# Attention of the first Swin block turned round: values stationary, row sums on VectorE, second normalisation on GpSimd

**Profiler page.** The page is one execution under the profiler, slowest core; times in us unless marked ns, Lnnn a source line. Parts: engine busy times, 40 slices in busy tenths (PEclk is TensorE's granted clock), DMA queues, the critical chain, the costliest instruction groups (busy, mean ns, idle before and its releaser), DMA issues.

```text
span 483.3 us, 15674 instructions; the slowest of 8 cores (478.6 to 483.3 us)
## 1 busy us (share of the span) xinstructions
PE 451.7 (93%) x6451; PEld 316.0 (65%) x6451; DVE 353.3 (73%) x1252; ACT 313.1 (65%) x538; POOL 287.0 (59%) x413
## 2 busy tenths in 40 slices
PE   6789999999997999898988988999999999999986
PEld 4366677767675676544343466777777777777764
DVE  7878777897749877224543899888888888888851
ACT  1367777778775777463352366777777777778851
POOL 5558688755545642145094469777777777766320
PEclk9899999999999999899999999999999999999997
DMA  6414800000000000034061000000000000000000
GB/s 137 131 13 89 176 6 3 1 3 1 1 3 3 1 3 2 1 91 120 5 171 37 1 3 1 15 14 16 14 14 16 14 15 14 15 14 17 14 14 25
DMA packets 15322, 14.93 MB, mean 31 GB/s; under 512 B 10160, under 2 KB 14036, under 8 KB 14932
## 3 DMA queue, kind: packets, MB, share of 16 engines
q1 hardware_dynamic: 11884, 11.08, 9.2%
q0 software_dynamic: 1536, 2.50, 2.1%
q10 hardware_dynamic: 1832, 0.37, 0.5%
HBM read 6.38 MB, written 2.41 MB: 18 GB/s over the span
## 4 chain that ended last, share of the span: by engine, by line
PE 78%; DVE 11%; POOL 4%; issue 3%; ACT 1%; DMA 1%; ACTq 0%; POOLq 0%; DVEq 0%
PE bank L567 15%; PE bank L577 11%; PE bank L522 6%; PE bank L425 6%; PE bank L512 6%; PE bank L499 5%; PE bank L487 4%; PE bank L543 4%; PE bank L470 4%; PE bank L477 4%; PE bank L1585 3%; PE bank L534 2%; PE bank L1185 2%; POOL last_rstd L772 1%; PE bank L1415 1%
## 5 line engine op out<-in xcount | busy, mean ns | idle before, releaser
L780 POOL TENSOR_TENSOR first_prob<-first_prob,first_row_max 128x512 f32<-128x512 f32 (+1 forms) x39 | 38.7, 993 | 41.5 <-DVE first_row_max L934 41.2
L780 POOL TENSOR_TENSOR last_prob<-last_prob,last_row_max 128x392 f32<-128x392 f32 x48 | 40.7, 851 | 23.4 <-DVE last_row_max L934 23.4
L772 POOL TENSOR_TENSOR last_rstd<-last_moments,minus_half 98x8 f32<-98x8 f32 (+1 forms) x19 | 27.7, 1457 | 36.9 <-DVE last_moments L880 36.9
L567 PE MATMUL bank<-last_xn_t,last_w 128*128 128x392 f32 x96 | 43.1, 539 | 1.2 <-ACT last_xn_t L673 1.2
L772 POOL TENSOR_TENSOR first_rstd<-first_moments,minus_half 128x8 f32<-128x8 f32 (+2 forms) x17 | 22.2, 1308 | 34.9 <-DVE first_moments L880 34.9
L567 PE MATMUL bank<-first_xn_t,first_w 128*128 128x512 f32 (+1 forms) x78 | 40.3, 608 | 1.0 <-ACT first_xn_t L673 1.0
L803 POOL TENSOR_SCALAR last_xn<-last_x_all,last_moments,last_rstd 98x96 f32<-98x96 f32 x56 | 39.9, 722 | 1.5
L1686 POOL DMA_DIRECT2D conv_down<-conv_front x48 | 23.7, 503 | 27.0 <-ACT conv_front L1210 26.8
L577 PE MATMUL bank<-last_w,last_hid_t 128*98 128x96 f32 x384 | 37.4, 254 | 0.0
L577 PEld LDWEIGHTS bank<-last_w,last_hid_t 128*98 128x98 f32 x384 | 35.2, 169 | 2.2 <-issue 0.7
L724 ACT ACT_TABLE_LOAD x27 | 34.6, 1283 | 0.5
(11 more groups left out here) (225 smaller groups left out, 1177.4 us busy)
## 6 DMA issues: line engine op xcount, KB each, us to landing
conv_down<-conv_front SPq DMA_DIRECT2D x48, 50.8 KB, 2.5
conv_down<-conv_front POOLq DMA_DIRECT2D x48, 50.8 KB, 2.2
conv_w_hyper<-L_Wh SPq DMA_DIRECT2D x2, 1188.0 KB, 11.3
y<-last_y SPq DMA_DIRECT2D x16, 147.0 KB
first_x_all<-x SPq DMA_DIRECT2D x1, 1392.0 KB, 8.0
first_x_all<-x SPq DMA_DIRECT2D x1, 768.0 KB, 6.6
first_w<-L_w ACTq DMA_DIRECT2D x2, 144.0 KB
last_w<-L_w SPq DMA_DIRECT2D x2, 144.0 KB
```

The costliest lines, as they stand in the source:

```text
L567: pe.matmul(by_token(h_bank[i], n), w1[:, i * P:(i + 1) * P], xn2_t[:, 0:n, :, :], start=True, stop=True).then_inc(h_done, 1)
L772: last = pool.tensor_tensor(rstd[:, norms, 0:n], moments[:, 5, norms, 0:n], minus_half[0:TOKENS, norms, 0:n], ALU.pow)
L780: pool.tensor_tensor(logits, logits, row_max[:, s, 0:2 * n].unsqueeze(2).to_broadcast([P, 2 * n, N]), ALU.subtract).then_inc(sub_done, 1)
```

**Timings so far.**

| what | measured |
|---|---|
| median of 3 runs | 485.27 us (484.13 to 486.1) |
| the profiled execution | 485.33 us, span of its slowest core 483.3 us |
| chain that ended last | PE 78%, DVE 11%, POOL 4%, issue 3% |
| share of the span that each is busy | PE 93%, DVE 73%, ACT 65%, POOL 59% |
| first block, 25 to 160 us, busy of 135 us | PE 128.78, DVE 105.07, ACT 98.11, POOL 89.33 us |
| granted TensorE clock, 25 to 160 us | 1.00 |
| the same stretch, 120 to 125 us, busy of 5 us | PE 5.00, DVE 2.94, ACT 2.64, POOL 4.43 us |
| clearing for the layers that follow, on POOL in steps 3 and 4 (L1108, L1109) | 2,898 ns and 770 ns in each |

**Task.**

```python
xn = _ln(x, norm1_gamma, norm1_beta)          # rolled by -SHIFT, cut into windows
qkv = xw @ qkv_w + qkv_b                      # 6 heads of 16 channels
attn = jnp.einsum('bhnd,bhmd->bhnm', q * scale, k) + bias   # + mask of shifted windows
attn = jax.nn.softmax(attn, axis=-1)
out = jnp.einsum('bhnm,bhmd->bhnd', attn, v).transpose(0, 2, 1, 3).reshape(Bn, N, DIM)
x1 = shortcut + (out @ proj_w + proj_b)       # merged and rolled back
h = _ln(x1, norm2_gamma, norm2_beta)
h = jax.nn.gelu(h @ mlp_w1 + mlp_b1, approximate=False)
return x1 + (h @ mlp_w2 + mlp_b2)
```

**Modification.** In the first block (`TURNED`), the values of two heads (128 keys of both heads by 32 channels) are the stationary operand and the transposed probabilities (64 columns) pass by. The output has channels on partitions, in three groups of 32, without the columns of ones. The softmax sums are taken by VectorE from the probabilities in SBUF (`sum_rows`), inverted there, spread over the 16 channels of each head by ScalarE (`spread_inverse`), transposed by TensorE in place of the attention's result, and copied to SBUF by ScalarE (`inv_t_copy`); VectorE multiplies the two (`scale_turned`). On TensorE the three transposes of probabilities stand together ahead of the query, and the transpose for the attention ahead of the scores. The second normalisation moves from VectorE to GpSimd, ahead of the first normalisation of quad `k+2`. The second block stays as it was.

```diff
--- before.py
+++ after.py
@@ -266,10 +266,11 @@
         self.xn2_t, self.att_t = (sb(f"{s}_t", [P, TILES, 2, N]) for s in ("xn2", "att"))
         self.q_t = sb("q_t", [C, TILES, 2, SLOT])
         self.k_t = sb("k_t", [C, 2, TILES, 2, N])
-        self.v_pair = [sb(f"v_pair{i}", [P, TILES, 2, SLOTS, 2 * HEAD_DIM + 2]) for i in range(2)]
+        self.v_pair = [sb(f"v_pair{i}", [P, TILES, 2, SLOTS, 2 * HEAD_DIM + (2 if from_image else 0)]) for i in range(2)]
         self.prob = [sb(f"prob{i}", [P, TILES, 2, SLOT]) for i in range(SLOTS)]
         self.row_max = sb("row_max", [P, SLOTS, TILES * 2])
         self.prob_t = [sb(f"prob_t{i}", [P, TILES, 2, SLOT]) for i in range(SLOTS)]
+        self.row_sum = None if from_image else sb("row_sum", [P, SLOTS, TILES, 2])
         self.inv_sum = sb("inv_sum", [P, TILES, HEADS])
         self.att = sb("att", [P, TILES, C])
         self.hid_t = sb("hid_t", [P, HIDDEN // P, TILES, 2, N])
@@ -313,6 +314,7 @@
     EARLY = 2
     UPPER_PLACED = 9
     FULL = N == SLOT
+    TURNED = x_in is not None
     ROWS = SLOT + N
     from_image, to_image = x_in is None, y_out is None
 
@@ -359,6 +361,8 @@
     def by_channel(ps):
         return ps[:, 0:TILES * C].rearrange("p (t c) -> p t c", t=TILES)
 
+    turned_ps = o_bank[0:C, :].rearrange("c (t w n) -> c t w n", t=TILES, w=2)
+    inv_ps = att_bank[0:C, :].rearrange("c (t w n) -> c t w n", t=TILES, w=2)
     scores = [s[:, :].rearrange("p (t e n) -> p t e n", t=TILES, e=2) for s in s_bank]
     out_ps = o_bank[:, 0:TILES * SLOTS * (2 * HEAD_DIM + 2)].rearrange(
         "p (t h d) -> p t h d", t=TILES, h=HEADS)
@@ -384,6 +388,8 @@
     max_done, sub_done, exp_done = sem("max_done"), sem("sub_done"), sem("exp_done")
     pt_done, pt_copied, av_done = sem("pt_done"), sem("pt_copied"), sem("av_done")
     inv_done, att_done = sem("inv_done"), sem("att_done")
+    if TURNED:
+        sums_taken, inv_t_copied = sem("sums_taken"), sem("inv_t_copied")
     att_t_done, att_t_copied = sem("att_t_done"), sem("att_t_copied")
     proj_done, x1_done = sem("proj_done"), sem("x1_done")
     xn2_done = sem("xn2_done")
@@ -524,8 +530,23 @@
                                      start=True, stop=True)
             last.then_inc(av_done, 1)
 
+        def weigh_turned(j):
+            pe.wait_ge(pt_copied, SLOTS * (j + 1))
+            pe.wait_ge(v_copied, j + 1)
+            if j > 0:
+                pe.wait_ge(att_t_copied, j)
+            for t in range(shape.tiles(j)):
+                for img in range(2):
+                    for s in range(SLOTS):
+                        heads = slice(2 * HEAD_DIM * s, 2 * HEAD_DIM * (s + 1))
+                        last = pe.matmul(turned_ps[heads, t, img, :], v_pair[j % 2][:, t, img, s, :],
+                                         prob_t[s][:, t, img, 0:N], start=True, stop=True)
+            last.then_inc(av_done, 1)
+
         def att_transposed(j):
             pe.wait_ge(att_done, j + 1)
+            if TURNED and j > 0:
+                pe.wait_ge(inv_t_copied, j)
             if j == MASKS_AT + 1:
                 later.wait_for_masks(pe)
             if from_image:
@@ -604,6 +625,9 @@
                 later.blocks_on_pe(pe, banks[0])
             if here:
                 attend(k, 0)
+            if here and TURNED:
+                attend(k, 1)
+                attend(k, 2)
             if k == -1:
                 before.wait_for_units(pe, GROUP + 2)
             if after:
@@ -618,13 +642,17 @@
                 before.sums(pe, 1)
             if k == -1 and from_image:
                 xn1_transposed(k + 2)
-            if here:
+            if here and TURNED:
+                weigh_turned(k)
+            elif here:
                 attend(k, 1)
                 attend(k, 2)
                 for s in range(SLOTS):
                     weigh(k, s)
             if prev:
                 xn2_transposed(k - 1)
+            if here and TURNED:
+                att_transposed(k)
             if k == QUADS and to_image:
                 pe.wait_ge(y_placed, UPPER_PLACED)
                 later.relu_on_pe(pe, banks[6], 0)
@@ -640,7 +668,7 @@
                 pe.matmul(o_bank[:, :], ones[:, 0:P], ones[:, :], start=True, stop=True)
             if prev:
                 hidden(k - 1, 0)
-            if here:
+            if here and not TURNED:
                 att_transposed(k)
             if prev:
                 hidden(k - 1, 1)
@@ -713,6 +741,22 @@
             act.wait_ge(att_t_done, j + 1)
             copy(att_t[0:C, 0:n], by_slot(att_bank, n)[0:C, :, :, 0:N]).then_inc(att_t_copied, 1)
 
+        def spread_inverse(j):
+            n = shape.tiles(j)
+            act.wait_ge(inv_done, j + 1)
+            if j > 0:
+                act.wait_ge(att_t_done, j)
+            copy(att[:, 0:n, :].rearrange("p t (h d) -> p (t h) d", d=HEAD_DIM),
+                 inv_sum[:, 0:n, :].rearrange("p t h -> p (t h)").unsqueeze(2).to_broadcast([P, n * HEADS, HEAD_DIM])
+                 ).then_inc(att_done, 1)
+
+        def inv_t_copy(j):
+            n = shape.tiles(j)
+            act.wait_ge(att_t_done, j + 1)
+            if j > 0:
+                act.wait_ge(proj_done, j)
+            copy(att_t[0:C, 0:n], inv_ps[:, 0:n]).then_inc(inv_t_copied, 1)
+
         def xn2_t_copy(j):
             n = shape.tiles(j)
             act.wait_ge(xn2_t_done, j + 1)
@@ -730,13 +774,17 @@
                     before.take_sum(act, i)
             if after:
                 query_copy(k + 1)
+            if here and TURNED:
+                spread_inverse(k)
             if prev:
                 xn2_t_copy(k - 1)
+            if here and TURNED:
+                inv_t_copy(k)
             if k == QUADS:
                 later.relu_on_act(act, banks[6], 0)
             if prev:
                 gelu(k - 1, 0)
-            if here:
+            if here and not TURNED:
                 att_t_copy(k)
             if prev:
                 gelu(k - 1, 1)
@@ -804,6 +852,15 @@
                                           rstd[:, 0, t:t + 1], ALU.subtract, ALU.mult)
             last.then_inc(xn1_done, 1)
 
+        def normalise2(j):
+            pool.wait_ge(rstd_done, j + 4)
+            if j > 0:
+                pool.wait_ge(xn2_t_done, j)
+            for t in range(shape.tiles(j)):
+                last = pool.tensor_scalar(xn2[:, t, :], tokens_of(j)[:, t, :], moments[:, 3, 1, t:t + 1],
+                                          rstd[:, 1, t:t + 1], ALU.subtract, ALU.mult)
+            last.then_inc(xn2_done, 1)
+
         def add_b2(j):
             pool.wait_ge(xn2_done, j + 1)
             if j == 0 and not from_image:
@@ -829,6 +886,8 @@
                     subtract_max(k, s)
             if norms_at(k):
                 inverse_roots(k)
+            if prev and TURNED:
+                normalise2(k - 1)
             if further:
                 normalise1(k + 2)
             if k == 1:
@@ -854,6 +913,8 @@
 
             for norm, j in norms_at(k):
                 if norm == 1:
+                    if TURNED and j > 0:
+                        dve.wait_ge(xn2_done, j)
                     add_attention(j)
                     dve.wait_ge(x1_done, j + 1)
                 else:
@@ -916,8 +977,8 @@
 
             for e in range(2):
                 for img in range(2):
-                    dst = v_pair[j % 2][SLOT * e:SLOT * e + N, 0:n, img, :,
-                                        (HEAD_DIM + 1) * e:(HEAD_DIM + 1) * e + HEAD_DIM]
+                    first = (HEAD_DIM if TURNED else HEAD_DIM + 1) * e
+                    dst = v_pair[j % 2][SLOT * e:SLOT * e + N, 0:n, img, :, first:first + HEAD_DIM]
                     last = dve.tensor_copy(dst, v_ps[SLOT * img:SLOT * img + N, 0:n, e, :, :])
             last.then_inc(v_copied, 1)
 
@@ -933,6 +994,24 @@
             dve.wait_ge(s_added, SLOTS * j + s + 1)
             dve.tensor_reduce(row_max[:, s, 0:2 * n], prob[s][:, 0:n, :, 0:N].rearrange("p t e n -> p (t e) n"),
                               AX.X, ALU.max).then_inc(max_done, 1)
+
+        def sum_rows(j):
+            n = shape.tiles(j)
+            for s in range(SLOTS):
+                dve.wait_ge(exp_done, SLOTS * j + s + 1)
+                last = dve.tensor_reduce(buffers.row_sum[:, s, 0:n, :], prob[s][:, 0:n, :, 0:N], AX.X, ALU.add)
+            last.then_inc(sums_taken, 1)
+            dve.wait_ge(sums_taken, j + 1)
+            if j > 0:
+                dve.wait_ge(att_done, j)
+            dve.reciprocal(inv_sum[:, 0:n, :].rearrange("p t (s e) -> p t s e", s=SLOTS),
+                           buffers.row_sum[:, :, 0:n, :].rearrange("p s t e -> p t s e")).then_inc(inv_done, 1)
+
+        def scale_turned(j):
+            n = shape.tiles(j)
+            dve.wait_ge(av_done, j + 1)
+            dve.wait_ge(inv_t_copied, j + 1)
+            dve.tensor_tensor(att_t[0:C, 0:n], turned_ps[:, 0:n], att_t[0:C, 0:n], ALU.mult).then_inc(att_t_copied, 1)
 
         def attention_out(j):
             n = shape.tiles(j)
```

(9 more changed lines are left out.)

**Outcome.** The kernel now needs 2.1% more time.

The changed kernel takes 495.45 us, the kernel before 485.09 us in the same comparison. These are medians of four runs each. The ratio is 1.021, 95% interval [1.0188, 1.0233]: about 10 us slower. The forecast was 488 us in a range of 481 to 494 us; its direction holds, its size and its range do not.

A forecast was written before the change was run, and what follows sets the result against it. TensorE sets the first block's pace, but a ring over other engines becomes as long, so the saving is lost; +0.05 us in 12 steps or so, 1 us in two and 1.4 us were summed to about +3 us: 488 us, range 481 to 494.

The forecast's parts named there:

- the start of the block: First steps of the first block: the prediction names no separate cost there, only about +0.05 us for each of 12 steps or so.
- the sum: Whole kernel: +0.05 us in each of 12 steps or so, two steps 1 us each, block's end 1.4 us; about +3 us.
- The turned weighing: TensorE, first block: the 24 products weighing values take 1.0 us instead of 1.52 us, saving 0.5 us a step.
- a ring of other engines: First block, second norm's transpose through copies, scaling, VectorE, GpSimd root and normalising: about 14.2 us, no shorter than the step.
- The two steps in which GpSimd also clears buffers: First block, GpSimd clearing 3.7 us of buffers: the ring falls 1 us behind in each of the two steps.
- The end of the block: End of the first block: it waits about 1.4 us longer for the slower normalisation.

**Why the forecast had the direction but not the size.**

The main cause of the 10 us is the second normalisation on GpSimd. Moved alone onto the kernel before, with the attention untouched, it gave 494.80 us, a ratio of 1.0219 [1.0156, 1.0283]; put back on VectorE with the turned attention kept, the kernel took 485.94 us, 1.0026 [0.9989, 1.0064] of the kernel before. The step of the forecast that failed is the start of the block, which it gave no cost: that step grew by 3.5 us in the median of the cores. With it went a term that was nowhere in the sum, the clock that TensorE loses behind longer waits.

- **The turned weighing: right in size.** The forecast took 1.0 us instead of 1.52 us from the scores, which also use small parts of the array. It measured 1.03 us. Why smaller stationary tiles are faster was not tested.
- **The saving is eaten by a ring of other engines: half right.** The forecast let TensorE alone want about 13.9 us a step (0.5 us saved, 0.2 to 0.3 us lost to waiting for all three copies), and summed variances, root, normalisation, transpose, two copies, scaling and bias additions to a ring of 14.2 us that would hold the step at its 14.15 us. Steps 5 to 7 became 0.65 us shorter in sum (14.2 to 14.0 us each), step 8 0.5 us, so 0.2 to 0.5 us a step came through. It came from the turned attention: with the move alone steps 6 and 7 took 13.95 and 14.34 us, as before (13.96 and 14.34), with the turned attention alone 13.80 and 14.12 us. The ring's parts do appear in the chain now and then, as here in the changed kernel (start us, us, what; L431 is a transpose, L701 the copy of the inverses, L1014 the scaling, L989 the bias additions):

```profile
130.67 0.59 PE bank L431 x4
...
131.78 0.59 ACT first_att_t L701
...
132.46 0.69 DVE first_att_t L1014
133.15 0.67 DVE first_prob L989 x2
```

  From the transpose to the bias addition it is 133.15 - 130.67 = 2.48 us, where 2.6 us was forecast. The ring is near the step's length, not over it.
- **The two steps in which GpSimd also clears buffers: right.** 1 us each was forecast; they grew by 1.3 us each. With the clears moved to a step in which GpSimd has room, the kernel took 493.22 instead of 495.45 us.
- **The end of the block: too small.** 1.4 us was forecast, for the slower normalisation. That part was about right: TensorE's wait grew from 0.35 to 1.94 us, and with the wait filled by unused matmuls the step of the last quad was 1.7 us longer than before. But the step grew by 3.4 us: behind the wait the granted clock fell to 0.53 on the slowest core, and three pieces of the hidden layer took 5.28 us, against 2.84 us with the wait filled.
- **The start of the block: the step that failed.** The sum priced the middle steps, read where TensorE had other work at the moment of the wait, and gave the start of the block nothing. In the step of the block's first second norm there is no MLP output yet to occupy TensorE. In the kernel before it already waited 0.51 us there for VectorE's normalisation, so the whole difference in speed showed: the wait became 2.69 us, 1.6 us more by the slower normalisation (2.70 us on GpSimd, 1.07 us on VectorE) and 0.5 us more because the shorter weighing ahead of it was done sooner. The step grew from 11.46 to 14.1 us with the full clock and, with the clock lost behind the wait, to 14.96 us in the median and 16.3 us on the slowest cores.
- **The clock was in no term.** Six and four unused matmuls, put in the two waits of the changed kernel, took it from 495.45 to 491.17 us, though GpSimd's normalisation came no sooner. The granted clock was full during the idle 2.7 us, 0.56 in the 6.8 us after it, and 1.00 behind the same place with the wait filled. The Trainium skill, "TensorE: Matmul & The Clock Gate", Part 1, describes a gate that passes half of the array's clock pulses when the engine has not been busy of late, and these figures agree. The wait of the same length left the clock untouched on core 0, where the step took 14.16 us against 16.31 us on core 7; as the time is that of the slowest of eight cores, a loss that only some cores have counts in full. The kernel before already showed the loss: in the step of the last quad its two slowest cores had about half the clock for over 3 us, and the step took 9.94 us there, where six cores took 8.25 us.
- **The sum itself.** Its terms are 0.05 us in each of 12 steps, 1 us in each of two, and 1.4 us at the end: 4.0 us, where it wrote about +3 us. The slip is 1 us of the 7.5 us that the forecast missed.

What the median cores add: 0.4 us in the step before the block's first second norm, 3.5 us in the step with it, 0.3 us in the next, 2.6 us in the steps with clears, -0.65 and -0.5 us in the middle, 0.6 us in the three after it, 3.35 us in the last: 9.6 us, against 10.4 us in the measured times. As medians of single stretches do not add up exactly, the slowest cores are the better check. Up to the end of these steps the slowest core of the profiled execution needed 201.58 us before and 211.70 us after, 10.1 us more: 4.85 us in the step of the first second norm, 2.4 us in the steps with clears, 2.8 us in the last. Of the 10.4 us, 4.3 us came back with the waits filled and 2.2 us with the clears moved, each alone. The two were not tried together, so that these add up is not shown.

Where the gain of the turned attention went: with the normalisation on VectorE the steps from the two with clears to the big middle one sum to 27.87 + 42.05 + 19.86 = 89.8 us against 28.29 + 42.63 + 20.40 = 91.3 us, a gain of 1.5 us. The step of the first second norm gives 0.9 us of it back. TensorE waits 1.22 us there instead of 0.51 us: 0.5 us of this is the weighing that ends sooner, and the normalisation now stands behind 1.87 us of row sums on VectorE. The step before it gives back another 0.4 us and the last one 0.2 us; where these arise was not traced, and neither was the 0.6 us in the three steps behind the big middle one in the changed kernel. The whole ended within the measurement of the kernel before.

The Trainium skill, "GPSIMD Engine Reference", in its opening lines, calls GpSimd the wrong choice for ordinary elementwise work, "where the Vector engine is roughly 2× faster". Here the four instructions that normalise a quad took 2.70 us on GpSimd and 1.07 us on VectorE, 2.5 times.

**What to carry to other kernels.**

Price a move between engines in the steps where the pipeline fills and drains as well as in its steady middle: an engine with slack in the middle can be the only one that is waited for at the edges, and there the whole difference in speed shows. When a change makes TensorE wait longer in such a place, read the granted clock of the stretch behind the wait on every core, already in the kernel before, and count that work at the lower rate as well. Before work goes to an engine, also look for the single steps in which that engine already has a second job.

**What the hardware showed that was not expected.**

- An idle time of 1.94 us on TensorE (core 7, to 202.80 us), after a stretch with short waits, was followed by 7.1 us with 0.53 of the clock granted; one of 2.71 us on core 0 was followed by no fall at all. In the kernel before, waits of 0.35 and 0.68 us in a row came ahead of 3.4 us with 0.53 and 0.51 granted on two cores, and ahead of 1.00 on core 1. So the length of the last wait alone does not tell whether the clock falls.
- 24 products of 128x32 values with 64 columns passing took 1.03 us, 43 ns each, against 63 ns each for 24 products of 128x64 with 34 columns. More columns through smaller stationary tiles were faster; the reason was not tested.
